# x turned as it lands, scale and attention biases moved behind the products: one layer of graph attention, linear attention and FFN on one core

## The chip, the cores and the metric

One core of one Trainium2 chip. The metric is the device time of one execution in microseconds; the kernel before takes 181.91 us (median of 3 runs). The engines are TensorE (PE; its weight loads are listed as PEld), VectorE (DVE), ScalarE (ACT), GpSimd (POOL) and SyncE (SP). SP issues nearly all transfers.

## The reference, cut to what matters

```python
xn = layernorm(x)                                  # x: 128 nodes x 768
# graph attention, layer 1: 8 heads of 768; layer 2: 1 head, input 6144
h = (xn @ W1).reshape(n, 8, 768)
e = leaky_relu((h . a_src)[src] + (h . a_dst)[dst], 0.2)   # 4096 edges
alpha = softmax of e over the edges of each dst
g = elu(segment_sum(h[src] * alpha, dst) + b1)
gnn = same layer on g with W2 (6144 x 768), + b2
# linear attention, 12 heads of 64, 256 features
q, k, v = xn @ qkv_w.T + qkv_b
q_p, k_p = relu(q @ proj_mat.T / 16) + 0.001, the same of k
mix = (q_p (k_p^T v)) / (q_p sum(k_p)) @ proj_w.T + proj_b
x = x + gnn + mix
x = x + gelu(layernorm(x) @ in_weight.T + in_bias) @ out_weight
```

Everything is float32.

## The kernel before

The weights are streamed once: 120 tiles of 128 x 768 (384 KB each), one per step, six steps for each of the groups in `ORDER` (line 36): h0 q k h1 v h2 h3 h4 h5 l0 h6 l1 h7 l2 ... l7 out. h0 to h7 are the heads of layer 1, q, k and v the attention's products, l0 to l7 the parts of layer 2, out the attention's projection. Step s is tile s. `FIRST[g]` and `LAST[g]` are a group's first and last step: h0 is steps 0 to 5, q 6 to 11, k 12 to 17, h1 18 to 23, v 24 to 29, h2 30 to 35.

A step is either *split* or *whole*. Split: ScalarE casts the tile to a rounded high part `w_hi` (line 352), VectorE subtracts it for the low part `w_lo` (line 542), and TensorE runs three passes of two matmuls of 384 columns (hi by hi, hi by lo, lo by hi; line 765). Whole (the steps in `WHOLE`): TensorE multiplies the tile in float32, and no other engine touches it. The accumulator banks `acc` alternate from group to group; `wk`, `small` and `plane` are the other banks of PSUM.

Tiles land in a ring of 12 buffers (`raw`); SP issues tile u once tile u - 12 is used up, and the small loads stand in the same queue behind the tile that a constant names (`ROWS_AFTER` and so on). ScalarE casts step i + 6 in its turn i, VectorE subtracts step i + 5 in its turn i. All other work is written into the same loop over i, in every engine: the tables `HEAD_AT` (for head 0), `BESIDE_AT` (heads 1 to 7) and `TAIL_AT` (layer 2) give for each stage how many steps behind the group's last step it stands; `PAIR_STARTS` gives the steps of the attention pairs. Each engine runs its instructions in order, so a stage that waits holds all that is behind it.

At the start, VectorE takes the statistics of x (lines 518 to 501), GpSimd raises the variance to -1/2 (line 333), VectorE writes the normalised x in three pieces (line 525), TensorE turns them (line 698) and ScalarE copies them out as `xT` (line 363). Before that TensorE runs 12 matmuls on ones (`keep_warm`, line 688). VectorE builds one-hots of the edges' ends in eight runs (line 509), five ahead of the low part of xT and three behind; TensorE counts the edges from them behind step 4 (line 776), 32 matmuls in bfloat16.

The biases of q, k, v are added by TensorE: a matmul of `pick`, which selects a row, with `row_parts`, which holds the bias rows in a high and a low part, closes each of these groups (`add_rows`, line 733). The products q and k are copied out by ScalarE (line 451), turned by TensorE (line 682, two steps behind the group), and copied into `qkT` (line 456).

Of the kernel before, what the change touches and what calls it, by code (L numbers as in the profile page):

```python
# [5 lines left out]
ALU = mybir.AluOpType  # L6
# [51 lines left out]
WHOLE = (0, 1, 2, 3, 4, 28, 41, 46, 63)  # L58
# [4 lines left out]
WARM_START = 12  # L63
# [5 lines left out]
STAGES = ("take scores row add_scores maximum exponent normalise "  # L69
          "scale_att turn_att turned_att aggregate add_b1 elu_exp elu hidden_hi hidden_lo").split()  # L70
# [36 lines left out]
def build_gps_layer(nc, x, src, dst, w1, w2, qkv, proj, vectors, b1, rows, pm, w_in, b_in, w_out, out):  # L107
    ctx = ExitStack()
    with ctx:
# [40 lines left out]
        pick = sb("pick", [P, 4, P], F32R)  # L150
# [15 lines left out]
        rstd = sb("rstd", [P, 1])  # L166
# [18 lines left out]
        xn = hf  # L185
# [28 lines left out]
        xn_ready, var_ready, pick_ready = sem("xn_ready"), sem("var_ready"), sem("pick_ready")  # L214
# [53 lines left out]
        def _(sp):  # L268
            sp.dma_start(x_sb[:, 0:HALF], x[:, 0:HALF]).then_inc(x_landed, 16)
            sp.dma_start(ends[:, 0, :], src).then_inc(edges_landed, 16)  # L270
# [4 lines left out]
            for u in range(LOADS):  # L275
# [37 lines left out]
        def _(pool):  # L313
            def pick_row(r):
                nc.gpsimd.tensor_scalar(pick[:, r, :], ones[:, :], ident[:, r:r + 1], ident[:, LOW + r:LOW + r + 1],
                                        ALU.mult, ALU.add).then_inc(pick_ready, 1)

# [11 lines left out]
            for r in range(2):  # L329
                pick_row(r)  # L330
            for n in range(2):
                pool.wait_ge(var_ready, n + 1)
                nc.gpsimd.tensor_tensor(rstd[:, :], vpe[:, :], minus_half[:, :], ALU.pow).then_inc(rstd_ready, 1)
                if n == 0:
                    for r in range(2, 4):
                        pick_row(r)
                    pool.wait_ge(pick_ready, 4)

                    nc.gpsimd.tensor_scalar(pick[:, 3, :], pick[:, 3, :].bitcast(F32), ident[:, ROWS - 1:ROWS],
# [6 lines left out]
        def _(act):  # L346
# [9 lines left out]
            act.dma_start(w_in_sb[:, :, :], w_in).then_inc(w_in_landed, 16)  # L356
# [13 lines left out]
            def take(c):  # L370
# [4 lines left out]
                nc.scalar.copy(halves(h[:, c % 2, :]), blocks(acc[BANK[g]])).then_inc(h_ready, 1)  # L375
# [34 lines left out]
            def elu_exp(c):  # L410
# [3 lines left out]
                nc.scalar.activation(et[:, :], yt[:, :], ACT.Exp, bias=minus_one[:, 0:1], scale=1.0).then_inc(elu_exp_ready, 1)  # L414

            def hidden_hi(c):
                act.wait_ge(elu_ready, c + 1)
                nc.scalar.activation(hid_hi[:, c * TB:(c + 1) * TB, :].rearrange("p t n -> p (t n)"), hf[:, :],
                                     ACT.Identity, bias=minus_one[:, 0:1], scale=1.0).then_inc(hid_hi_done, 1)
# [69 lines left out]
        def _(dve):  # L489
# [142 lines left out]
            for i in range(len(STEPS)):  # L632
                if i == LOW_ROWS_AT:
                    low_rows()
                if i == COUNTED_AT:
                    counts()
# [308 lines left out]
```

## Time and profile before

| | us |
|---|---|
| runs | 181.89, 181.91, 182.68; median 181.91 |
| profiled execution, device time | 181.65 |
| its span | 179.9 |
| TensorE, VectorE, ScalarE busy | 173.9, 159.3, 143.2 |
| moved by DMA | 55.75 MB, mean 310 GB/s |

The span is shorter than the device time by 1.75 us, which lies around it. A busy share is an average over stages, and matmuls are pipelined, so their durations overlap: the spacing of starts, not the duration, is what one costs. "Issue" in a chain is time in which an engine waited for nothing that is shown.

### The profile page before, as it was taken

Reading aid. Unit: us, or ns where it says so; the run is one execution under the profiler, and the core shown is the slowest. Engines: PE = TensorE matmul, PEld = TensorE weight load, DVE = VectorE, ACT = ScalarE, POOL = GpSimd, SP = SyncE. Lnnn points to the kernel's source line nnn. Section 1 sums busy time; section 2 is a strip of 40 time slices with the busy share of each in tenths; the row PEclk is TensorE's granted clock in tenths of the full one; section 3 lists DMA queues with packets and bytes.
Section 4 is the critical chain, followed back from the end, with each engine's and each line's share of the span. In section 5 each row is a group of like instructions: output and inputs, shape, how many; then the busy total and the mean of one; then the engine's idle time right before and its main releaser. Section 6 shows DMA issues by size and latency. Waiting matters only on the chain.

```text
span 179.9 us, 3056 instructions
## 1 busy us (share of the span) xinstructions
PE 173.9 (97%) x1055; PEld 160.5 (89%) x1055; DVE 159.3 (89%) x266; ACT 143.2 (80%) x252; POOL 6.9 (4%) x18
## 2 busy tenths in 40 slices
PE   7999999899999999999999999999999999999992
PEld 7769999798989987989989799999999999999760
DVE  3899996998999989999996999999999899999361
ACT  3149958987999986798988989987999999784631
POOL 7500000100000000000000000000000000000010
PEclk9999999999999999999999999999999999999999
DMA  5999999999999999989997399999999999920002
GB/s 148 326 400 402 405 368 385 402 408 397 402 406 404 342 342 380 359 297 287 409 399 308 78 347 384 318 261 390 342 284 292 342 391 409 396 97 0 0 0 87
DMA packets 20178, 55.75 MB, mean 310 GB/s; under 512 B 2778, under 2 KB 3642, under 8 KB 20164
## 3 DMA queue, kind: packets, MB, share of 16 engines
q1 hardware_dynamic: 19588, 55.02, 83.4%
q10 hardware_dynamic: 576, 0.56, 1.0%
q8 instruction: 8, 0.13, 0.3%
q14 instruction: 6, 0.05, 0.1%
HBM read 55.17 MB, written 0.39 MB: 309 GB/s over the span
## 4 chain that ended last, share of the span: by engine, by line
PE 78%; DMA 11%; DVE 3%; SPq 3%; ACT 2%; issue 1%; ACTq 0%
PE acc L765 59%; DMA raw<-in_w_dram 7%; PE wk L805 6%; DMA raw<-in_qkv_dram 4%; PE wk L815 4%; PE small L829 3%; SPq L286 2%; PE small L838 1%; DVE w_lo L542 1%; ACT w_hi L352 1%; PE wk L682 1%; PE small L891 1%; PE plane L797 1%; DVE hf L666 1%; PE plane L793 1%
## 5 line engine op out<-in xcount | busy, mean ns | idle before, releaser
L542 DVE TENSOR_TENSOR w_lo<-raw,w_hi 128x768 fp32r<-128x768 f32 x111 | 100.7, 951 | 4.8 <-ACT w_hi L352 4.6
L352 ACT CAST w_hi<-raw 128x768 fp32r<-128x768 f32 x111 | 90.7, 850 | 8.8 <-DMA raw<-in_qkv_dram 3.2
L765 PE MATMUL acc<-w_hi,xT_hi 128*128 128x384 f32 x114 | 32.0, 362 | 0.0
L765 PE MATMUL acc<-w_hi,xT_lo 128*128 128x384 f32 x114 | 29.2, 336 | 0.0
L765 PE MATMUL acc<-w_lo,xT_hi 128*128 128x384 f32 x114 | 29.1, 336 | 0.0
L765 PE MATMUL acc<-w_hi,hid_hi 128*128 128x384 f32 x96 | 25.7, 348 | 0.0
L765 PE MATMUL acc<-w_hi,hid_lo 128*128 128x384 f32 x96 | 24.4, 335 | 0.0
L765 PE MATMUL acc<-w_lo,hid_hi 128*128 128x384 f32 x96 | 24.4, 335 | 0.0
L765 PEld LDWEIGHTS acc<-w_hi,xT_hi 128*128 128x128 f32 x114 | 19.4, 189 | 2.3 <-issue 0.7
L765 PEld LDWEIGHTS acc<-w_hi,xT_lo 128*128 128x128 f32 x114 | 20.6, 188 | 0.0
L765 PEld LDWEIGHTS acc<-w_lo,xT_hi 128*128 128x128 f32 x114 | 20.6, 188 | 0.0
L573 DVE CUSTOM_DVE_ANT_0 dump<-h,vecs 128x768 f32<-128x768 f32 x18 | 17.2, 957 | 2.0 <-ACT h L375 1.2
L765 PEld LDWEIGHTS acc<-w_hi,hid_lo 128*128 128x128 f32 x96 | 17.3, 188 | 0.0
L765 PEld LDWEIGHTS acc<-w_lo,hid_hi 128*128 128x128 f32 x96 | 17.3, 188 | 0.0
L765 PEld LDWEIGHTS acc<-w_hi,hid_hi 128*128 128x128 f32 x96 | 16.5, 189 | 0.8 <-issue 0.7
L406 ACT ACTIVATE yt<-wk,b_sb 128x128 f32<-128x128 f32 x48 | 13.3, 386 | 0.4 <-PE wk L805 0.4
L765 PE MATMUL acc<-raw,xT 128*128 128x384 f32 x36 | 12.8, 493 | 0.1
L805 PE MATMUL wk<-attT,h 128*128 128x128 f32 x96 | 12.0, 275 | 0.0
L805 PEld LDWEIGHTS wk<-attT,h 128*128 128x128 f32 x96 | 11.8, 191 | 0.0
L765 PEld LDWEIGHTS acc<-raw,xT 128*128 128x128 f32 x36 | 6.4, 190 | 3.9 <-ACT xT L363 0.4
L375 ACT COPY h<-acc 128x768 f32<-128x768 f32 x9 | 7.2, 802 | 1.2 <-PE acc L765 1.2
L414 ACT ACTIVATE et<-yt,columns 128x768 f32<-128x768 f32 x8 | 7.9, 990 | 0.0
(122 smaller groups left out, 187.3 us busy)
## 6 DMA issues: line engine op xcount, KB each, us to landing
raw<-in_w_dram SPq DMA_DIRECT2D x96, 384.0 KB, 6.3
raw<-in_qkv_dram SPq DMA_DIRECT2D x18, 384.0 KB, 9.9
vecs<-in_vectors_dram SPq DMA_DIRECT2D x9, 768.0 KB, 6.4
raw<-in_proj_dram SPq DMA_DIRECT2D x6, 384.0 KB, 5.1
x_sb<-in_x_dram SPq DMA_DIRECT2D x1, 192.0 KB, 2.9
x_sb<-in_x_dram ACTq DMA_DIRECT2D x1, 192.0 KB, 3.2
out_dram<-yt ACTq DMA_DIRECT2D x1, 192.0 KB, 2.1
out_dram<-yt SPq DMA_DIRECT2D x1, 192.0 KB, 2.3
```

The source lines that it names most:

```text
L286: sp.dma_start(raw[:, u % RAW, :, :], weight_view(u)).then_inc(raw_landed[u % RAW], 16)
L352: nc.scalar.copy(w_hi[:, n % PARTS, :], raw_of(s)).then_inc(hi_done, 1)
L375: nc.scalar.copy(halves(h[:, c % 2, :]), blocks(acc[BANK[g]])).then_inc(h_ready, 1)
L406: last = nc.scalar.activation(yt[:, t * P:(t + 1) * P], block(wk, t), ACT.Identity, bias=b1_sb[:, c, t:t + 1], scale=1.0)
L414: nc.scalar.activation(et[:, :], yt[:, :], ACT.Exp, bias=minus_one[:, 0:1], scale=1.0).then_inc(elu_exp_ready, 1)
L542: nc.vector.tensor_tensor(w_lo[:, n % PARTS, :], raw_of(s), w_hi[:, n % PARTS, :].bitcast(F32), ALU.subtract).then_inc(lo_done, 1)
L573: return nc.vector.tensor_tensor_reduce(out=dump[:, :], in0=h[:, c % 2, :], in1=vecs[:, a, :], scale=1.0, scalar=0.0, op0=ALU.mult, op1=AL ...
L666: nc.vector.tensor_tensor(hf[:, c0:c1], acc[BANK[G_OUT]][:, a, 0:c1 - c0], x_sb[:, c0:c1], ALU.add).then_inc(res_ready, 1)
L765: last = nc.tensor.matmul(bank[:, a, 0:c1 - c0], left, right[:, c0:c1], start=opens and k == 0, stop=closes and k == len(passes) - 1)
L805: last = nc.tensor.matmul(block(wk, t), h[:, c % 2, cols], attT[:, :], start=True, stop=True)
L815: last = nc.tensor.matmul(wk[:, h, m * MF:(m + 1) * MF], pm_sb[rows_, m * P:(m + 1) * P], qkT[rows_, t, :, :].rearrange("p a n -> p (a n)" ...
L829: last = nc.tensor.matmul(small[:, h * P:(h + 1) * P], feats[:, h, k_at:k_at + P], feats[:, h, q_at:q_at + P], start=(m == 0), stop=(m == 1))
```

## The change

x is turned as it lands, not normalised. The mean is turned too (one more transpose, into `plane`), and VectorE subtracts it from the turned x, so `xT` is centred but not scaled; the scale (rstd) is applied where ScalarE copies out h, q, k and v. The biases of q, k and v no longer come from TensorE's row matmuls: three bias rows are loaded at the start and turned into columns (`att_bias`). Those of q and k are added in ScalarE's copies of the turned q and k, six activations in place of two copies each. That of v is added to the turned attention output, in its high and its low part. The rows of proj and b2 stay as they were, and are loaded behind step 47. Besides: 6 warm-up matmuls for 12; 10 whole steps for 9, at other places; the two score dots of a head are two stages; the constant -1 is given as a number; loads and stages move by a step or more.

```diff
-WHOLE = (0, 1, 2, 3, 4, 28, 41, 46, 63)
+WHOLE = (0, 1, 2, 3, 28, 38, 47, 48, 60, 64)
-WARM_START = 12
+WARM_START = 6
-HEAD_AT = dict(zip(STAGES, (1, 13, 17, 17, 16, 19, 17, 20, 22, 21, 24, 25, 26, 27, 29, 32)))
-BESIDE_AT = dict(zip(STAGES, (1, 2, 7, 7, 8, 8, 9, 10, 12, 11, 13, 14, 15, 16, 19, 21)))
-TAIL_AT = dict(zip(STAGES, (0, 1, 2, 1, 2, 3, 6, 5, 5, 5)))
+HEAD_AT = dict(zip(STAGES, (2, 13, 14, 17, 16, 16, 18, 17, 20, 23, 22, 24, 25, 26, 27, 30, 31)))
+BESIDE_AT = dict(zip(STAGES, (1, 2, 2, 7, 7, 8, 8, 9, 10, 12, 12, 13, 14, 15, 16, 19, 21)))
+TAIL_AT = dict(zip(STAGES, (0, 1, 1, 2, 1, 3, 3, 6, 5, 6, 5)))
-QK_TAKE, QK_TURN, QK_TURNED, V_TAKE = 0, 2, 2, 3
-PAIR_STARTS = (32, 45, 51, 57, 64, 70)
+QK_TAKE, QK_TURN, QK_TURNED, V_TAKE = 0, 2, 2, 2
+PAIR_STARTS = (32, 45, 51, 58, 64, 69)
-AO_TURN, AO_HI, AO_LO = (PAIR_STARTS[-1] + k for k in (12, 12, 13))
+AO_TURN, AO_HI, AO_LO = (PAIR_STARTS[-1] + k for k in (11, 12, 13))
-HOT_BEFORE_LO, HOT_BEHIND_LO = 5, 3
+HOT_BEFORE_LO, HOT_BEHIND_LO = 4, 4
-COUNT_AT, COUNTED_AT, SCALED_AT = 4, 10, 17
+COUNT_AT, COUNTED_AT, SCALED_AT = 3, 10, 18
-ROWS_AFTER, SMALLS_AFTER, VECS_AFTER, FIRST_VECS_AFTER = 6, 18, 13, 16
-ROW_SPLIT_AT, LOW_ROWS_AT = 2, 4
+ROWS_AFTER, SMALLS_AFTER, VECS_AFTER, FIRST_VECS_AFTER = 47, 23, 12, 18
+ROW_SPLIT_AT, LOW_ROWS_AT = 60, 61
+W_IN_AFTER, SUM_AT = 14, 13
...
 # SP's queue
-            sp.dma_start(ends[:, 0, :], src).then_inc(edges_landed, 16)
...
+                if u == 0:
+                    sp.dma_start(ends[:, 0, :], src).then_inc(edges_landed, 16)
+                if u == W_IN_AFTER:
+                    sp.dma_start(w_in_sb[:, :, :], w_in).then_inc(w_in_landed, 16)
...
 # ScalarE
-            act.dma_start(w_in_sb[:, :, :], w_in).then_inc(w_in_landed, 16)
+            act.dma_start(dump[0:3, :], rows[0:3]).then_inc(att_bias_landed, 16)
-            for k, (t0, t1) in enumerate(PIECES):
-                act.wait_ge(xT_psum, k + 1)
-                piece = small[:, 0:P] if k == 0 else wk[:, k - 1, 0:(t1 - t0) * P]
-                nc.scalar.copy(xT[:, t0:t1, :].rearrange("p t n -> p (t n)"), piece).then_inc(xT_f_ready, 1)
+            for a in range(2):
+                act.wait_ge(xT_psum, a + 1)
+                nc.scalar.copy(x_turned[:, a * HALF:(a + 1) * HALF], wk[:, a, 0:HALF]).then_inc(x_turned_ready, 1)
+            act.wait_ge(att_bias_psum, 1)
+            nc.scalar.copy(att_bias[:, :, :].rearrange("p t n -> p (t n)"), small[:, 0:3 * TB]).then_inc(att_bias_ready, 1)
...
-                        nc.scalar.copy(halves(qk[:, :]), blocks(acc[BANK[g]])).then_inc(qkv_ready, 1)
+                        nc.scalar.activation(halves(qk[:, :]), blocks(acc[BANK[g]]), ACT.Identity,
+                                             scale=rstd[:, 0:1]).then_inc(qkv_ready, 1)
...
-                        for a in range(2):
-                            last = nc.scalar.copy(qkT[:, 3 * a:3 * a + 3, n, :],
-                                                  wk[:, a, 0:HALF].rearrange("p (t n) -> p t n", t=3))
+                        for t in range(TB):
+                            last = nc.scalar.activation(qkT[:, t, n, :], block(wk, t), ACT.Identity,
+                                                        bias=att_bias[:, t, n:n + 1], scale=1.0)
...
 # VectorE
-            dve.wait_ge(rstd_ready, 1)
-            for t0, t1 in PIECES:
-                cols = slice(t0 * P, t1 * P)
-                nc.vector.tensor_scalar(xn[:, cols], x_sb[:, cols], mv[:, 0:1], rstd[:, 0:1],
-                                        ALU.subtract, ALU.mult).then_inc(xn_ready, 1)
+            for k, (t0, t1) in enumerate(PIECES):
+                if k == 0:
+                    dve.wait_ge(mean_psum, 1)
+                dve.wait_ge(x_turned_ready, 1 if t1 <= TB // 2 else 2)
+                nc.vector.tensor_tensor(xT[:, t0:t1, :], x_turned[:, t0 * P:t1 * P].rearrange("p (t n) -> p t n", n=P),
+                                        plane[:, 0:P].unsqueeze(1).broadcast_to([P, t1 - t0, P]),
+                                        ALU.subtract).then_inc(xT_f_ready, 1)
...
 # TensorE
-            turn_x(0)
-            turn_x(1)
+            for a, landed in enumerate((x_landed, x_landed_2)):
+                pe.wait_ge(landed, 16)
+                for t in range(3 * a, 3 * a + 3):
+                    last = nc.tensor.transpose(block(wk, t), x_sb[:, t * P:(t + 1) * P], ident[:, :])
+                last.then_inc(xT_psum, 1)
+            pe.wait_ge(mean_ready, 1)
+            nc.tensor.transpose(plane[:, 0:P], mv[:, 0:1].broadcast_to([P, P]), ident[:, :]).then_inc(mean_psum, 1)
+            pe.wait_ge(att_bias_landed, 16)
+            for t in range(TB):
+                last = nc.tensor.transpose(small[:, 3 * t:3 * t + 3], dump[0:3, t * P:(t + 1) * P], ident[0:3, 0:3])
+            last.then_inc(att_bias_psum, 1)
...
-                if rows_close:
-                    last = add_rows(g, bank)
...
-                if i == 0:
-                    turn_x(2)
```

## Rows read from the trace of the kernel before

**Rows 1.** The page, busy time of each engine (share of the span).

```profile
PE 173.9 (97%) x1055; PEld 160.5 (89%) x1055; DVE 159.3 (89%) x266; ACT 143.2 (80%) x252; POOL 6.9 (4%) x18
```

**Rows 2.** Windows: us, busy us by engine, granted clock, DMA share, GB/s.

```profile
10.00:15.00 5.00, 5.00 (x26) 3.20 (x25) 4.76 (x8) 2.67 (x4) 0.00 (x0) 1.00 1.03 402
...
34.16:170.00 135.84, 135.84 (x837) 1.00 0.87 319
```

**Rows 3.** Chain of waits in order of time: start, us, what.

```profile
20.81 11.75 DMA raw<-in_w_dram
...
33.31 0.80 ACT qk L451
...
35.04 3.13 PE acc L765 x18
...
45.97 0.35 PE acc L733 x2
46.32 1.34 PE wk L805 x12
```

**Rows 4.** Timeline of TensorE: start, us, operation, count, idle before.

```profile
1.15 5.20 PEld L688 LDWEIGHTS plane<-ones 128*128 128x128 f32 x24 [1.15 <-POOL ones L321]
...
6.60 0.42 PE L698 MATMUL small<-ident,hf 128*128 128x128 f32 x1
...
9.11 5.33 PE L765 MATMUL acc<-raw,xT 128*128 128x384 f32 x16
...
14.42 2.00 PE L776 MATMUL small<-scratch 128*128 128x128 bf16 x32
...
34.16 0.88 PE L682 MATMUL wk<-ident,qk 128*128 128x128 f32 x6 [0.68 <-ACT qk L451]
```

**Rows 5.** Timeline of VectorE over the first 14 us.

```profile
4.90 0.21 DVE L500 BATCH_NORM_AGGREGATE mv<-stats 128x2 f32<-128x12 f32 x1
...
7.30 3.15 DVE L509 TENSOR_TENSOR scratch<-column,endf 128x1024 bf16<-128x1024 bf16 x5
...
...
12.11 1.88 DVE L509 TENSOR_TENSOR scratch<-column,endf 128x1024 bf16<-128x1024 bf16 x3
```

**Rows 6.** Window of 2 to 3 us: us, granted clock, DMA share, GB/s.

```profile
2.00:3.00 1.00, 1.00 0.69 215
```

**Rows 7.** Timeline of ScalarE, casts that follow a landing.

```profile
13.43 0.83 ACT L352 CAST w_hi<-raw 128x768 fp32r<-128x768 f32 x1 [0.21 <-DMA raw<-in_qkv_dram]
...
14.65 0.83 ACT L352 CAST w_hi<-raw 128x768 fp32r<-128x768 f32 x1 [0.38 <-DMA raw<-in_qkv_dram]
...
27.03 0.84 ACT L352 CAST w_hi<-raw 128x768 fp32r<-128x768 f32 x1 [1.68 <-DMA raw<-in_qkv_dram]
28.24 0.84 ACT L352 CAST w_hi<-raw 128x768 fp32r<-128x768 f32 x1 [0.38 <-DMA raw<-in_w_dram]
...
29.73 3.68 ACT L352 CAST w_hi<-raw 128x768 fp32r<-128x768 f32 x4
```

**Rows 8.** Groups by form: operation, count, busy us, mean ns of one.

```profile
L542 DVE TENSOR_TENSOR w_lo<-raw,w_hi 128x768 fp32r<-128x768 f32 x111 | 100.7, 951 | 4.8 <-ACT w_hi L352 4.6
...
L406 ACT ACTIVATE yt<-wk,b_sb 128x128 f32<-128x128 f32 x48 | 13.3, 386 | 0.4 <-PE wk L805 0.4
...
L418 ACT ACTIVATE hid_hi<-hf,columns 128x768 fp32r<-128x768 f32 x8 | 7.7, 959 | 0.0
...
L375 ACT COPY h<-acc 128x768 f32<-128x768 f32 x9 | 7.2, 802 | 1.2 <-PE acc L765 1.2
```

**Rows 9.** Who waited for whom: us in total, times, longest.

```profile
ACT attT L397 <- PE plane L797: 5.1, 7, 1.2
```

**Rows 10.** DMA issues from 1.5 to 1.9 us: KB, us to landing.

```profile
raw<-in_w_dram SPq DMA_DIRECT2D x1, 384.0 KB, 5.6
```

**Rows 11.** Timeline of TensorE, the start of step 27.

```profile
42.30 0.51 PE L765 MATMUL acc<-w_hi,xT_hi 128*128 128x384 f32 x2
```

**Rows 12.** Timeline of VectorE, the low parts of steps 27 and 29.

```profile
40.99 1.82 DVE L542 TENSOR_TENSOR w_lo<-raw,w_hi 128x768 fp32r<-128x768 f32 x2
```

More of the change, by code:

```diff
@@ L374, in take @@
                     act.wait_ge(agg_psum, c - 1)
-                nc.scalar.copy(halves(h[:, c % 2, :]), blocks(acc[BANK[g]])).then_inc(h_ready, 1)
+                if c < HEADS:
+                    act.wait_ge(rstd_ready, 1)
+                    nc.scalar.activation(halves(h[:, c % 2, :]), blocks(acc[BANK[g]]), ACT.Identity,
+                                         scale=rstd[:, 0:1]).then_inc(h_ready, 1)
+                else:
+                    nc.scalar.copy(halves(h[:, c % 2, :]), blocks(acc[BANK[g]])).then_inc(h_ready, 1)
             def add_scores(c):
@@ L413, in elu_exp @@
                     act.wait_ge(elu_ready, c)
-                nc.scalar.activation(et[:, :], yt[:, :], ACT.Exp, bias=minus_one[:, 0:1], scale=1.0).then_inc(elu_exp_ready, 1)
+                nc.scalar.activation(et[:, :], yt[:, :], ACT.Exp, bias=-1.0, scale=1.0).then_inc(elu_exp_ready, 1)
             def hidden_hi(c):
@@ L418, in hidden_hi @@
                 nc.scalar.activation(hid_hi[:, c * TB:(c + 1) * TB, :].rearrange("p t n -> p (t n)"), hf[:, :],
-                                     ACT.Identity, bias=minus_one[:, 0:1], scale=1.0).then_inc(hid_hi_done, 1)
+                                     ACT.Identity, bias=-1.0, scale=1.0).then_inc(hid_hi_done, 1)
             def keep_att(t):
@@ L461, in _ @@
                     for a in range(2):
-                        last = nc.scalar.copy(v1[:, a * 6:a * 6 + 6, 0:MD],
-                                              acc[BANK[G_V]][:, a, 0:HALF].rearrange("p (h d) -> p h d", d=MD))
+                        last = nc.scalar.activation(v1[:, a * 6:a * 6 + 6, 0:MD],
+                                                    acc[BANK[G_V]][:, a, 0:HALF].rearrange("p (h d) -> p h d", d=MD),
+                                                    ACT.Identity, scale=rstd[:, 0:1])
                     last.then_inc(qkv_ready, 1)
@@ L466, in _ @@
                     act.wait_ge(aoT_psum, 1)
-                    nc.scalar.copy(halves(ao_hi[:, :]), blocks(wk)).then_inc(aoT_hi_done, 1)
+                    for t in range(TB):
+                        last = nc.scalar.activation(ao_hi[:, t * P:(t + 1) * P], block(wk, t), ACT.Identity,
+                                                    bias=att_bias[:, t, 2:3], scale=1.0)
+                    last.then_inc(aoT_hi_done, 1)
                 if i + LEAD_HI < len(STEPS) and SPLIT[i + LEAD_HI]:
@@ L628, in divide @@
                                         ALU.mult).then_inc(ao_ready, 1)
-            stages = {"scores": scores, "maximum": maximum, "normalise": normalise, "elu": elu, "hidden_lo": hidden_lo}
+            stages = {"scores": scores, "more_scores": more_scores, "maximum": maximum, "normalise": normalise, "elu": elu, "hidden_lo": hidden_lo}
             pair_stages = {"features": features, "divide": divide}
@@ L636, in _ @@
                     counts()
+                if i == SUM_AT:
+                    dve.wait_ge(w_in_landed, 16)
+                    nc.vector.tensor_reduce(w_sum[:, :], w_in_sb[:, :, :].rearrange("p t c -> p c t"), AXIS.X,
+                                            ALU.add).then_inc(w_sum_ready, 1)
+                if i == SUM_AT + 4:
+                    dve.wait_ge(sums_psum, 1)
+                    nc.vector.tensor_copy(w_total[:, :], plane[:, 0:HID]).then_inc(w_total_ready, 1)
                 if i == SCALED_AT:
@@ L657, in _ @@
                     dve.wait_ge(aoT_hi_done, 1)
-                    nc.vector.tensor_tensor(halves(ao_lo[:, :]), blocks(wk), halves(ao_hi[:, :].bitcast(F32)),
-                                            ALU.subtract).then_inc(aoT_lo_done, 1)
+                    for t in range(TB):
+                        cols = slice(t * P, (t + 1) * P)
+                        last = nc.vector.scalar_tensor_tensor(out=ao_lo[:, cols], in0=block(wk, t), scalar=att_bias[:, t, 2:3],
+                                                              in1=ao_hi[:, cols].bitcast(F32), op0=ALU.add, op1=ALU.subtract)
+                    last.then_inc(aoT_lo_done, 1)
                 if i + LEAD_LO < len(STEPS) and SPLIT[i + LEAD_LO]:
@@ L728, in add_rows @@
             def add_rows(g, bank):
-                pe.wait_ge(pick_ready, 5)
+                pe.wait_ge(pick_ready, 2)
                 pe.wait_ge(row_parts_ready, 1)
                 for a, (c0, c1) in enumerate(parts_of(g)):
-                    last = nc.tensor.matmul(bank[:, a, 0:c1 - c0], pick[:, {G_Q: 0, G_K: 1, G_V: 2, G_OUT: 3}[g], :],
-                                            row_parts[:, c0:c1], start=(g == G_OUT), stop=(g != G_OUT))
-                return last
+                    nc.tensor.matmul(bank[:, a, 0:c1 - c0], pick[:, :], row_parts[:, c0:c1], start=True, stop=False)
             def step(s, parts=(0, 1)):
@@ L741, in step @@
                 ends_here = j == GROUPS[g][2] - 1
-                rows_close = ends_here and g in (G_Q, G_K, G_V)
-                closes = ends_here and g != G_OUT and g not in G_L2_PARTS[:-1] and not rows_close
+                closes = ends_here and g != G_OUT and g not in G_L2_PARTS[:-1]
                 if j == 0:
```

69 lines of the change are left out of this document (32 added, 37 removed).

## The prediction, made before the changed kernel ran

> **What bounds the kernel now.** I read the page first. TensorE is busy for 97% of the span, VectorE for 89%, ScalarE for 80% [rows 1]. The table of windows then shows TensorE busy for every bit of 34.16 to 170.00 us [rows 2]. In the chain of waits in order of time, everything from 34.16 to the last product is TensorE's, and a short tail follows [rows 3]. Inside that stretch only work taken off TensorE shortens the kernel. Ahead of it the chain is a transfer: a weight tile issued at 20.81 lands at 32.55, ScalarE casts it, copies the k product (33.31, 0.80 us), and TensorE's turn of k starts at 34.16. TensorE stood 0.68 us for it [rows 4]. By the order written in the code, that cast is step 22's (ScalarE's loop at i=16, i+6), and the k copy stands at i=17 behind it. So the end is the landing of step 22's tile, plus 1.6 us, plus TensorE's work after the turn. Anything earlier counts only if it moves that landing, or if it makes TensorE later than the copy.
>
> The timelines of the first 16 us give the rest: six more warm-up matmuls than will be left, the normalised x turned in pieces, the first four whole steps behind step 0 from 9.11, the edge count at 14.42 [rows 4], VectorE's one-hots done at 13.99 [rows 5].
>
> **Work on TensorE behind the turn of k.**
> - The bias rows of v go: 45.97, 0.35 us [rows 3]. Gain 0.35. (Those of q and k, as large, go ahead of the turn, where TensorE has slack: no direct gain.)
> - Whole steps. Four whole steps and w_in's sum (some 0.15) lie between 9.11 and 14.42, 1.29 us a step [rows 4]; 18 matmuls, three split steps, take 3.13 us, 1.04 each [rows 3]. A whole step costs 0.25 us more. Behind the turn were 28, 41, 46, 63; now 28, 38, 47, 48, 60, 64: two more. Loss 0.50. In exchange VectorE loses two subtractions of 0.95 and ScalarE two casts of 0.83 [rows 7].
> - The proj and b2 rows stay, only their split moves from steps 2 and 4 to 60 and 61: about as much again on either engine, about what one of those wholes gives back. The attention output's turn is 2 steps earlier, its cast becomes six activations. Six with a bias on the same shape run 0.277 us apart (13.3 us for 48), so 1.66 for one of 0.83; VectorE's one subtraction of 0.95 becomes six. A sixth of 0.95 is 0.16 and the activation's 128 columns cost 0.28, so 0.95 to 1.7 in all [rows 8]. The turned bank's next user is head 7's aggregation, ten steps on, and the parts themselves are read by the last group alone: nothing on the path. If the two engines had no room there it would be that difference, 0.8.
> - Head scores are cut in two stages, turned attention is fetched one stage later. ScalarE waited 5.1 us in seven waits for that turn [rows 9]; a 0.85 us cast now fills this. TensorE's aggregation then comes one step (1.04) after the turn, and the fetch lasts 0.27. Zero, 0.1 to 0.3 per head if ScalarE is late. On SP's queue the vectors' loads of later heads move one tile earlier, in front of one tile more while SP waits for the previous head's scores. From 34.16 on the engines are busy 0.87 of the time with transfers [rows 2], so the stream has room to be late. Zero; 0.5 if head 1's load, the one within the full stretch, comes late.
>
> Together +0.15 us.
>
> **The landing of step 22's tile.** The DMA engines move 402 GB/s over 10 to 15 us [rows 2]: the stream is full, so bytes ahead of step 22 are time. ScalarE's early casts start as tiles land, which times them. A tile of 384 KB (393,216 bytes) at 402 GB/s takes 0.98 us. What changes:
> - The two loads of the rows, between steps 6 and 7, go to step 47. The casts of 6 and 7 start at 13.43 and 14.65, the second when its tile lands [rows 7]: 1.22 apart, so 0.24 is won.
> - pm and b1 go from behind step 18 to behind 23. Step 17 to 18 is 27.03 to 28.24, and step 19 is cast at 29.73 [rows 7] (I take 0.1 off, since the qkT copies came before it): 2.6 us for two tiles, 0.65 over 1.96. Won for steps 19 to 23.
> - Vectors of head 0 go from behind 16 to behind 18, still ahead of 22. Zero.
> - w_in (144 KB) goes from the start to behind step 14: its bytes at 400 GB/s are 0.37 us, but it ran when the stream was not full: 215 GB/s over 2 to 3 us [rows 6], at which it is 0.68. Net 0 to 0.3 won; I take 0.2.
> - The first tile is issued at 1.23 in place of 1.70, and src behind it. The engines are only 0.69 busy from 2 to 3 us [rows 6], so 0 to 0.31 is won; I take 0.2.
> Sum 0.9 to 1.5; I take 1.3. Against it, the k copy gains a scale operand. A 768-column copy lasts 0.80, a 768-column activation with a column operand 0.96 [rows 8]: +0.15. The turn of k starts at 34.16 - 1.3 + 0.15 = 33.0.
> The Trainium skill, "ScalarE: Activation LUTs", section "What ACT_TABLE_LOAD costs", gives about 93 ns for each per-partition operand; by it alone the turn would start 0.06 us earlier. The rows differ by more, and I keep them.
>
> **Is TensorE there by 33.0?** Start: x lands as now, its six turns need no statistics, two copies (some 0.5 each) follow, the mean is known at 5.11 [rows 5], its turn (0.42, as the first one at 6.60 [rows 4]) is there by 5.65, and VectorE's three subtractions end at 6.9. Their 768 columns are 0.95 by the plain subtraction [rows 8], and I take 0.15 more for each start. Now xT is complete only behind turn_x(2), at 9.1. The turned bias rows wait for a 9 KB load behind dst on ScalarE's queue; six turns at the warm-up's 0.21 [rows 4] are 1.3 at most, at the warm 0.11 of [rows 3] 0.7, all ahead of step 0, which the first tile covers. Step 0 needs the first tile too, which now lands 5.6 us after 1.70 [rows 10], at 7.3: so the earlier x brings only what that tile brings. I put step 0 at 6.6. Four whole steps end at 11.8, without turn_x(2), 0.3 us of the stream. The edge count then waits for VectorE: endf, four one-hot runs (0.63 each, 3.15 for five), the low part of xT (0.95), four more, begun at 6.95, end at 13.2 (13.99 now, with w_in's reduction between, which has gone to step 13) [rows 5]. Count 1.8 (the row's 2.00 less the drain), so step 4 starts at 15.0. Sixteen split steps, the turn of q (six of the 0.11, 0.6) and w_in's sum (0.1) put TensorE at the turn of k at 32.4, 0.6 before the copy. The copy bounds, as it does now.
>
> **After it.** The k copies into qkT become six activations, 1.66 for two of 0.48: ScalarE is 0.7 later at 36 us; its casts of steps 25 to 27 stand behind it, VectorE's low parts behind these, TensorE behind them. The narrowest place that I find is step 27: its low part, the first of two from 40.99, ends at 41.94 and TensorE comes at 42.30 [rows 11, 12]. VectorE's chain (scaled, two dots, lows 23 to 27) begins some 1.0 earlier, if pm and b1 are there by 33.3. Zero to 0.4 us of wait; I take 0.1.
> Sum: -1.15 (turn of k) + 0.15 + 0.1 = -0.9. The profiled execution took 181.65 with a span of 179.9, so 180.75; the median of the runs is 0.26 above it, 181.0. I say 180.9, since ScalarE loses the column operand on sixteen 768-column activations (bias -1.0), by the same two forms up to 0.15 each, in the chain that feeds VectorE's narrow places. A change of 0.5% (0.91 us) is about what can be told from none: the forecast sits just beyond it.
>
> **Rivals.**
> A. As above, 180.9, own range 180.5 to 181.5: 0.48.
> B. The gain is eaten by the feeding engines: the DMA gives only 0.9 (low ends), and ScalarE's six qkT copies or late pm and b1 make TensorE wait 0.4 at steps 25 to 27. -0.75 + 0.15 + 0.4 = -0.2, 181.7. For it: slack 0.36 at step 27 [rows 11, 12]. Against: VectorE's own work begins earlier with the tile. 0.27.
> C. Slower: the clock. The warm-up matmuls are 24 halves in 5.2 us, 0.217 each, where the 128-column halves of an aggregation take 0.112 (12 in 1.34) [rows 3, 4]: TensorE ran at 1.2 GHz until the first turn at 6.60 (0.42 us [rows 4]) and at 2.4 in the whole steps from 9.11 on. That was after 5.5 us without a break. Now six matmuls end near 3.8, and turns with gaps follow. Each whole step at 1.2 costs 1.29 more. With k cold steps TensorE reaches the turn of k at 32.4 - 1.4 + 1.29 k: the wait for the one-hots (1.4) and the copy (0.6) hide 1.5 such steps, and from 2.2 on the gain is gone. With all four it is 36.2, 2.0 behind 34.16, and with the 0.15 of work 183.9 to 184.1; with three, 182.8. 0.11.
> The Trainium skill, "TensorE: Matmul & The Clock Gate", Part 4 (PE-mode transpose), says that transposes do not count as work that lifts the clock; by it the turns of x would not help, and the rise would come only during the whole steps. No run here has yet shown which of the two holds.
> D. The stream wins 1.8 or more, the copy comes at 32.5 and TensorE itself bounds: -1.7 + 0.15 = -1.5, 180.3. 0.14.
>
> **Numbers.** Three quarters of A, and D: faster 0.50. A quarter of A, and B: same 0.39. C: slower 0.11. The range leaves C out and reaches over D and B, with their unknown ends: 180.0 to 182.2.
>
> **What would show it.** The turn of k at 33.0 behind a ScalarE copy that waited for step 22's cast; no idle TensorE after it; step 0 near 6.6, the count near 13.2, behind a one-hot. Wrong if warm-up spacing (0.21) is still seen in the third whole step, if TensorE waits for low parts after the turn, or if the cast of step 22 starts within 0.7 us of 32.58.

## The result, and the profile after

The change made the kernel slower: 182.69 us against 181.87 for the kernel before (medians of 22 runs each, side by side on the same chips), ratio 1.004 with a 95% interval of 1.0024 to 1.0056. The prediction, 180.9 and faster, has the wrong sign, and the time lies above its range. The profiled execution took 182.54 us with a span of 180.8, which is 0.9 more than the profiled one before.

The page of the kernel after, busy time by engine (for [rows 1]), and the shares of its chain by engine:

```profile
PE 172.3 (95%) x1042; PEld 157.2 (87%) x1042; DVE 159.4 (88%) x270; ACT 145.3 (80%) x264; POOL 5.4 (3%) x15
...
PE 62%; DVE 16%; DMA 13%; ACT 5%; issue 2%; ACTq 0%; DVEq 0%
```

TensorE is busy for 1.6 us less, and the end comes later. More than all of that is the warm-up, 2.93 us in place of 5.49, which lies ahead of the path. Behind the turn of k it has a little more to do, and it now waits there where it did not. The chain says the same. Before, it was TensorE's without a break from 34.16 on, down to the tail [rows 3]; now VectorE and ScalarE hold 21% of the span. To find the places I set the start of each step beside the same step of the kernel before, in the timelines of TensorE:

| place | after minus before, us |
|---|---|
| step 0 | -0.80 |
| steps 20 to 27, behind the turn of k | -0.61 |
| step 30, behind v's rows and the aggregation of head 0 | -0.43 |
| steps 66 and 76, behind two more whole steps | 0.0 |
| step 89 | -0.10 |
| step 90, behind the turn of head 7's scores | +0.33 |
| steps 91 to 119, behind head 7's aggregation | +0.86 |

Three places cost time. The turn of k comes 0.6 us earlier where 1.15 was forecast (in this execution; below it varies); 0.5 is lost at head 0's aggregation, near 45 us; 1.0 at head 7's, near 138 us. The rest is as in the prediction: v's bias rows gave 0.35 (so head 0's aggregation cost 0.53: the wait of 0.28, and 0.26 because its matmuls take 1.60 in place of 1.34), the two whole steps about 0.4 (0.5 forecast).

**The start.** Timeline of TensorE after, to be read beside [rows 4] (start, us, operation, count, idle before):

```profile
1.16 2.64 PEld L709 LDWEIGHTS plane<-ones 128*128 128x128 f32 x12 [1.16 <-POOL ones L324]
3.99 1.17 PE L717 MATMUL wk<-ident,x_sb 128*128 128x128 f32 x6
5.30 0.32 PE L720 MATMUL plane<-ident,mv 128*128 128x128 f32 x1
...
6.16 0.53 PE L723 MATMUL small<-ident,dump 3*128 3x3 f32 x6 [0.54 <-DMA dump<-in_rows_dram]
6.62 5.43 PE L785 MATMUL acc<-raw,xT 128*128 128x384 f32 x16
...
12.94 2.00 PE L795 MATMUL small<-scratch 128*128 128x128 bf16 x32 [0.89 <-DVE scratch L517]
...
33.55 0.87 PE L703 MATMUL wk<-ident,qk 128*128 128x128 f32 x6 [0.87 <-ACT qk L458]
```

Step 0 starts at 6.62 (6.6 forecast) and the count at 12.94 (13.2). The whole steps follow each other by 1.29, the first of them too: TensorE is at its higher level, 2.4 GHz, in all of them, after a warm-up of half the length; that is not so in every execution (rival C below). Step 0's number is right and its reason is not: the first tile, which was to set it, landed at 5.75, and TensorE stood 0.54 us for the bias rows of q, k and v (`dump`), which landed at 6.12. At the turn of k TensorE stands 0.87 us for ScalarE's copy, so that copy still bounds, as before [rows 4].

**Place 1, the turn of k.** Timeline of ScalarE after, the casts of tiles 21 and 22 and the k copy:

```profile
30.41 0.84 ACT L353 CAST w_hi<-raw 128x768 fp32r<-128x768 f32 x1 [0.16 <-DMA raw<-in_w_dram]
31.86 0.84 ACT L353 CAST w_hi<-raw 128x768 fp32r<-128x768 f32 x1 [0.61 <-DMA raw<-in_w_dram]
...
32.60 0.89 ACT L458 ACTIVATE qk<-acc,rstd 128x768 f32<-128x768 f32 x1
```

Tile 22 is cast 1.45 us behind tile 21, where a full stream brings one in 0.98. It landed at 31.84; before, at 32.55 [rows 3]. The windows of the same stretch show the hole (us, granted clock, DMA share, GB/s):

```profile
28.00:30.00 2.00, 1.00 1.04 403
30.00:32.00 2.00, 1.00 1.09 291
32.00:34.00 2.00, 1.00 1.02 383
```

The engines are full, yet move 291 GB/s. The 256-wide matrix pm and b1 are on the way then, in rows of 1,024 and 192 bytes, and the 3,072-byte packets of the weight tiles take some 155 to 185 ns beside them (the median of each half microsecond from 30.5 to 32) instead of 125. They stand behind tile 23 in SP's queue, *after* tile 22, and delay it all the same.

Part of the late landing is this execution's. The kernels e1, e2 and e5 below have the same loads up to there, and their tile 22 landed at 31.20, 31.62 and 31.25, 1.37, 1.18 and 1.19 us behind tile 21. So of the four executions none reached the full stream's spacing, and the mean landing is 31.48, 1.07 before that of the kernel before.

**Place 2, head 0's aggregation.** ScalarE after, then TensorE after:

```profile
43.61 1.79 ACT L353 CAST w_hi<-raw 128x768 fp32r<-128x768 f32 x2 [1.55 <-DMA raw<-in_w_dram]
45.31 0.26 ACT L404 COPY attT<-plane 128x128 f32<-128x128 f32 x1
```

```profile
44.01 0.27 PE L816 MATMUL plane<-ident,att 128*128 128x128 f32 x1
...
45.62 1.60 PE L824 MATMUL wk<-attT,h 128*128 128x128 f32 x12 [0.28 <-ACT attT L404]
```

The turned attention is in PSUM before 44.3. Its fetch (`attT`) now stands behind the cast of tile 32, which waits until 44.55 for the landing; so it starts at 45.31 and TensorE waits. Before, the aggregation began at 46.32 with no wait [rows 3]. The chain after names the same link (start, us, what):

```profile
37.49 7.06 DMA raw<-in_w_dram
...
44.59 0.72 issue
45.31 0.27 ACT attT L404
...
45.62 1.60 PE wk L824 x12
```

**Place 3, head 7.** Chain after, from the attention output's parts to head 7's aggregation:

```profile
128.69 0.87 ACT ao_hi L478 x3
...
130.18 1.64 DVE ao_lo L677 x6
131.82 2.60 DVE w_lo L551 x3
134.43 0.20 DVE score L597
134.64 0.87 DVE w_lo L551
135.51 0.87 DVE hid_lo L618
136.38 0.20 DVE score L603
136.62 0.18 DVE columns L605
136.82 0.02 ACT att L398
...
137.85 0.83 ACT w_hi L353
138.69 0.17 ACT attT L404
138.90 1.60 PE wk L824 x12
```

The low part of the attention output takes VectorE 1.64 us for the one subtraction of 0.95, the high part takes ScalarE 1.71 for 0.86. From there VectorE has no gap until head 7's softmax, which comes late, and head 7's aggregation waits for it. The kernel before has no such wait.

### The profile page after: what moved, and what is told of

Its sections match the earlier page's. It is cut to its first block, busy times and chain, and to the rows that moved or that the text cites. A ratio compares the mean times of both kernels' runs of the same rounds, so it can differ in the third digit from the quotient of the medians.

```text
span 180.8 us, 3045 instructions
## 1 busy us (share of the span) xinstructions
PE 172.3 (95%) x1042; PEld 157.2 (87%) x1042; DVE 159.4 (88%) x270; ACT 145.3 (80%) x264; POOL 5.4 (3%) x15
## 4 chain that ended last, share of the span: by engine, by line
PE 62%; DVE 16%; DMA 13%; ACT 5%; issue 2%; ACTq 0%; DVEq 0%
PE acc L785 46%; DMA raw<-in_w_dram 11%; DVE w_lo L551 7%; PE wk L824 5%; PE wk L834 4%; PE small L848 3%; DVE scratch L517 3%; ACT w_hi L353 2%; DMA x_sb<-in_x_dram 2%; PE small L857 1%; DVE dump L579 1%; DVE ao_lo L677 1%; ACT yt L413 1%; PE small L910 1%; ACT ao_hi L478 1%
## 5 line engine op out<-in xcount | busy, mean ns | idle before, releaser
L551 DVE TENSOR_TENSOR w_lo<-raw,w_hi 128x768 fp32r<-128x768 f32 x110 | 99.5, 951 | 4.8 <-ACT w_hi L353 4.7
L785 PE MATMUL acc<-w_hi,xT_hi 128*128 128x384 f32 x112 | 30.7, 354 | 0.0
L785 PE MATMUL acc<-w_hi,xT_lo 128*128 128x384 f32 x112 | 28.6, 335 | 0.0
L785 PE MATMUL acc<-w_lo,xT_hi 128*128 128x384 f32 x112 | 28.5, 335 | 0.0
L785 PE MATMUL acc<-raw,xT 128*128 128x384 f32 x40 | 14.2, 491 | 0.0
L785 PEld LDWEIGHTS acc<-raw,xT 128*128 128x128 f32 x40 | 7.2, 190 | 3.7 <-issue 0.2
L618 DVE SCALAR_TENSOR_TENSOR hid_lo<-hf,hid_hi 128x768 fp32r<-128x768 f32 x8 | 7.6, 953 | 0.0
L612 DVE SCALAR_TENSOR_TENSOR hf<-et,yt 128x768 f32<-128x768 f32 x8 | 7.6, 952 | 0.0
```

The costliest lines, as they stand in the source:

```text
L551: nc.vector.tensor_tensor(w_lo[:, n % PARTS, :], raw_of(s), w_hi[:, n % PARTS, :].bitcast(F32), ALU.subtract).then_inc(lo_done, 1)
L612: nc.vector.scalar_tensor_tensor(out=hf[:, :], in0=et[:, :], scalar=1.0, in1=yt[:, :], op0=ALU.min, op1=ALU.max).then_inc(elu_ready, 1)
L618: nc.vector.scalar_tensor_tensor(out=hid_lo[:, at, :].rearrange("p t n -> p (t n)"), in0=hf[:, :], scalar=-1.0, in1=hid_hi[:, at, :].rearr ...
L785: last = nc.tensor.matmul(bank[:, a, 0:c1 - c0], left, right[:, c0:c1], start=opens and k == 0, stop=closes and k == len(passes) - 1)
```

## The experiments

"Before" was timed beside them on the same chips: 181.74 us next to the first four, 181.78 next to e5 to e8, 182.00 next to e9 to e12. Each has twelve executions, e10 eight; each ratio is to the kernel before, with its 95% interval.

**e1_fetch: the turned attention fetched as before (place 2).**

```diff
-HEAD_AT ...: turn_att 23, turned_att 22
+HEAD_AT ...: turn_att 22, turned_att 21
-BESIDE_AT ...: turned_att 12
+BESIDE_AT ...: turned_att 11
```

> The changed kernel with the fetch of the turned attention put back to where it was (in front of the cast of the same turn; for head 0 turn and fetch one step earlier). Theory (order): the changed kernel's TensorE stood before head 0's aggregation at 45.0 us because the fetch stands behind a cast that waited for tile 32, and before head 7's at 138.5 because it stands behind a cast. Expected: the first wait gone (0.4 to 0.5 us), the second reduced to under 0.1 (0.2 less), the turn of head 7 still late by 0.3 to 0.4; time 0.4 to 0.7 us below the changed kernel, 182.0 to 182.3. Rival (load): VectorE and ScalarE are simply too full behind step 30, whatever the order, and the wait moves to the next low part or score: no change, 182.7.

Measured: 182.93, ratio 1.0057 [1.0034, 1.0079]. A miss: both waits for the fetch are gone (head 7's turn is still waited for, 0.38, as expected), but the time is no lower, as the rival had it. Timeline of TensorE:

```profile
44.55 1.50 PE L824 MATMUL wk<-attT,h 128*128 128x128 f32 x12
...
49.69 1.13 PE L834 MATMUL wk<-scratch,pm_sb 64*128 64x256 f32 x8 [0.37 <-ACT yt L413]
...
126.92 0.85 PE L703 MATMUL wk<-ident,scratch 128*128 128x128 f32 x6 [0.51 <-ACT yt L413]
```

The aggregation starts 1.07 us earlier than in after's profile, 0.64 of it because the turn of k came earlier in this execution. Then TensorE waits 0.37 at 49.69 and 0.51 at 126.92, both for the six activations `yt` that stand behind casts of ScalarE. The waits at place 2 are real, but taking them away alone wins nothing: what was won was lost again at the next stage that stands behind a cast.

**e2_aolate: the attention output's turn and parts moved from behind steps 80 to 82 to 105 to 107 (place 3).**

```diff
-AO_TURN, AO_HI, AO_LO = (PAIR_STARTS[-1] + k for k in (11, 12, 13))
+AO_TURN, AO_HI, AO_LO = (PAIR_STARTS[-1] + k for k in (36, 37, 38))
```

> The changed kernel with the attention output's turn and its high and low parts 25 steps later (turns 105 to 107 in place of 80 to 82), everything else as it is. Theory (place): the six activations and VectorE's 1.64 us stand in front of head 7's scores and make its turn late; away from there the waits at 136.6 and 138.5 us go, 0.8 to 0.95 us; the wait at 45 stays. 181.8 to 182.0. Rival (load): the work itself is too much for engines with 1.3 to 2 us of lead over TensorE at steps 98 to 108, and TensorE waits for low parts there instead, by 0.5 us or more: 182.5 or above.

Measured: 181.73, ratio 0.9998 [0.9976, 1.002]; the profiled executions differ from after's by 0.8. Head 7 in TensorE's timeline, with no wait:

```profile
136.22 0.27 PE L816 MATMUL plane<-ident,att 128*128 128x128 f32 x1
...
137.39 1.50 PE L824 MATMUL wk<-attT,h 128*128 128x128 f32 x12
```

This one line takes back all that the change had lost against the kernel before.

**e3_smalls: pm and b1 behind tile 26, VectorE's scaled features of head 0 behind step 22 (place 1).**

```diff
-SCALED_AT 18, SMALLS_AFTER 23
+SCALED_AT 22, SMALLS_AFTER 26
```

> The changed kernel with pm and b1 loaded behind tile 26 in place of 23, and the scaling of them 4 turns later. Theory (small packets): queued behind tile 23, their small packets already held up tile 22, which came 1.45 us behind tile 21; now tile 22 comes 0.98 behind 21, lands near 31.35, and the turn of k starts near 33.0 in place of 33.5. The time falls by 0 to 0.5 us (182.2 to 182.7), fully only if no wait behind it gives the time back. Rival (own pace): the gap of tile 22 is something else in the stream (an instruction fetch), and stays: turn of k at 33.5, 182.7.

Measured: 182.30, ratio 1.0023 [0.9996, 1.0049]. Windows of the stream, then ScalarE's cast of tile 22, then TensorE's turn of k:

```profile
30.00:32.00 2.00, 1.00 1.04 406
32.00:34.00 2.00, 1.00 1.05 320
```

```profile
31.34 0.84 ACT L353 CAST w_hi<-raw 128x768 fp32r<-128x768 f32 x1 [0.16 <-DMA raw<-in_w_dram]
```

```profile
33.03 0.87 PE L703 MATMUL wk<-ident,qk 128*128 128x128 f32 x6 [0.36 <-ACT qk L458]
```

The hole moves to 32:34, and tile 22 comes 0.99 behind tile 21, where the four executions with the old place show 1.18 to 1.45. In all seven profiles of the changed kernel with pm and b1 behind tile 26 the spacing is 0.96 to 0.99 (e3, e4, e6, e7, e10, e11, e12). So the small packets do delay the tile ahead of them, by 0.2 to 0.5 us. The turn of k is at 33.03, the prediction's 33.0. The time is 0.3 to 0.4 below after's, which is within the noise of the two. That the landing itself (31.32) is 0.5 earlier than in after's profile is in part the execution.

**e4_all3: the edits of e1, e2 and e3 together.**

> The three edits together. If the three waits are what was lost: -0.45 (aggregation of head 0) - 0.9 (head 7) - 0.4 (turn of k) = -1.8 against the changed kernel, 180.9 to 181.2, which is the time forecast at first. If the load decides: 182.2 or more.

Measured: 181.51, ratio 0.9986 [0.9962, 1.001]: a miss. The turn of k came 1.58 earlier than in the kernel before, and TensorE stood further on:

```profile
45.12 1.60 PE L824 MATMUL wk<-attT,h 128*128 128x128 f32 x12 [0.72 <-ACT attT L404]
...
50.53 1.13 PE L834 MATMUL wk<-scratch,pm_sb 64*128 64x256 f32 x8 [0.54 <-ACT yt L413]
```

The chain there is a transfer again, tile 35, with ScalarE's `yt` behind its cast:

```profile
37.68 10.29 DMA raw<-in_w_dram
...
48.74 1.66 ACT yt L413 x6
```

The stream runs at some 400 GB/s until about 55 us (399 over 40 to 50, 408 over 50 to 55). In the profiles of these kernels tile 35 lands between 46.6 and 48.2, whatever is reordered ahead of it; before, at 47.18. In this profile, what TensorE had won it gave back in front of stages that stand behind the casts of tiles 31 to 35.

**e5_ao_one: place 3 again, at the old place, with one cast and one subtraction for the attention output. It leaves out v's bias.**

```diff
-for t in range(TB): last = nc.scalar.activation(ao_hi[... t ...], block(wk, t), ACT.Identity, bias=att_bias[:, t, 2:3], scale=1.0)
+nc.scalar.copy(halves(ao_hi[:, :]), blocks(wk))
-for t in range(TB): last = nc.vector.scalar_tensor_tensor(out=ao_lo[:, cols], in0=block(wk, t), scalar=att_bias[:, t, 2:3], ...)
+nc.vector.tensor_tensor(halves(ao_lo[:, :]), blocks(wk), halves(ao_hi[:, :].bitcast(F32)), ALU.subtract)
```

> The changed kernel with the attention output's high and low parts made by one ScalarE cast and one VectorE subtraction, as before the change; it leaves out the bias of v. Place in the order as in the changed kernel (turns 80 to 82). Theory (VectorE's six): the 0.7 us longer low part, plus its wait for the 0.85 us longer high part, is what reaches head 7's scores: the turn of head 7 is waited for no more (0.36 gone), the aggregation behind it still for 0.2; time 0.4 to 0.7 below the changed kernel, 182.0 to 182.3. Rival (place): it is the earlier place of the turn, beside head 7's scores, that costs, however long the parts take: 182.5 to 182.7.

Measured: 181.66, ratio 0.999 [0.9972, 1.0007]; head 7's aggregation no longer waits. VectorE in this kernel, and in after:

```profile
129.94 0.95 DVE L672 TENSOR_TENSOR ao_lo<-wk,ao_hi 128x768 fp32r<-128x768 f32 x1
```

```profile
130.18 1.64 DVE L677 SCALAR_TENSOR_TENSOR ao_lo<-wk,att_bias,ao_hi 128x128 fp32r<-128x128 f32 x6 [0.19 <-ACT ao_hi L478]
```

It gives as much as e2 (1.0 at the end, more than the 0.4 to 0.7 expected), with the parts where they were. So the cause is the six instructions for one, at a place just ahead of head 7's softmax: the earlier turn by itself costs nothing, and away from there (e2) the six cost nothing that shows. Which of the two engines it is was not taken apart, as e5 shortens both.

**e6_best: the edits of e2 and e3; e12_best_again: the same kernel next to e9 to e11.**

> The changed kernel with the late attention output (turns 105 to 107) and pm and b1 behind tile 26; the fetch stays as changed. Theory (full stream): the transfers are full until about 50 us, so tile 32 and 35 land at 44.1 and 47.0 whatever is moved ahead of them; the turn of k comes at 33.0, the wait before head 0's aggregation (0.3) stays, and of the 0.5 gained at the turn of k some 0.5 is kept, as in the run with pm and b1 alone. With the late attention output: 181.2 to 181.5, 0.3 to 0.6 below the kernel before. Rival (the gain of one is lost to the other, as with the three edits together): 181.6 to 181.8.

> The best kernel once more, on the chip of the two above, as their yardstick: turn of k between 32.7 and 33.5 as tile 22 lands between 31.0 and 31.8; 181.0 to 181.5.

Measured: 181.26, ratio 0.9961 [0.994, 0.9983], and 181.16, 0.9959 [0.9933, 0.9986]. Three lines of constants turn 0.4% slower into 0.4% faster. In the first profile the aggregation of head 0 waits 0.19, in the second 0.69: the landings near 45 us differ between executions.

**e10_best_order: e6, with the fetch one stage earlier for head 0 and b1's addition one step earlier.**

```diff
-HEAD_AT ...: turn_att 23, turned_att 22, add_b1 25
+HEAD_AT ...: turn_att 22, turned_att 21, add_b1 24
```

> The best so far (late attention output, pm and b1 behind 26) with, for head 0 alone, the turned attention fetched before the cast of tile 32 and b1 added before the cast of tile 35. Theory (order): both casts wait for transfers at 44 and 47 us, so TensorE's wait before head 0's aggregation (0.2 to 0.3) goes and the attention features are not held at 49: 0.2 to 0.4 less, 180.9 to 181.1. Rival: ScalarE now waits for TensorE in front of those casts, and the wait comes back at a low part or at head 1's aggregation: 181.3, no change.

Measured: 180.72, ratio 0.9933 [0.991, 0.9957]; no wait at either place:

```profile
44.82 1.50 PE L824 MATMUL wk<-attT,h 128*128 128x128 f32 x12
...
49.51 1.13 PE L834 MATMUL wk<-scratch,pm_sb 64*128 64x256 f32 x8
```

The lowest median of all, below both kernels. It is 0.44 below e12, the same kernel without the two moves on the same chip; with eight and twelve executions that is at the edge of the noise. It fits e1, where `yt` took the wait over: here both stages move. But it also leaves the fetch of heads 1 to 7 as changed, where e1 and e4 move it, so the runs make this account likely and do not show it.

**e7_best_wholes: e6 with the eight whole steps (0, 1, 2, 3, 28, 41, 46, 63).**

> The same with the whole steps 0 to 3, 28, 41, 46, 63: two fewer behind the turn of k, 0.50 us less on TensorE, and 1.9 us more for VectorE. If VectorE's lead there (2 us and more at steps 42 to 80) carries it: 0.5 below the kernel with ten, 180.7 to 181.0, the lowest of all. If VectorE has no room, TensorE waits for low parts near steps 42 to 50 or 86 to 105, and it is the same as with ten or above, 181.3 to 182.

Measured: 181.28, ratio 0.9967 [0.9944, 0.9989], the same as e6 within some 0.4 us. The two extra whole steps cost TensorE about 0.4 in the step table, but that is not there in the medians, and neither are waits for low parts. In its profile tile 21, up to which all is as in e6, landed at 30.80 against 30.06, and the turn of k was only 0.68 earlier than before, so the profile cannot settle it.

**e11_best_warm12: e6 with 12 warm-up matmuls for 6.**

> The best so far with 12 warm-up matmuls, so that x is turned from 6.4 us on in place of 3.95 and step 0 begins near 8.3 in place of 6.3. Theory (the stream sets the first 33 us): the edge count waits for VectorE's one-hots, which move with xT, 1.5 to 2 us later; TensorE had to wait 0 to 0.5 for the k copy in any case, so 1.0 to 1.7 us of it shows at the end: 182.3 to 183. Rival (the start is hidden altogether, up to the turn of k): 181.3. This tells what the earlier x is worth.

Measured: 181.76, ratio 0.9991 [0.9974, 1.0009], against 181.16 of the same kernel with six on the same chip (e12): 0.6 us, at the edge of the noise, and between what the two theories expected. x is turned at 6.44 instead of 4.08 in e12, the count slips, and the turn of k is where it is in the kernel before:

```profile
6.44 0.86 PE L717 MATMUL wk<-ident,x_sb 128*128 128x128 f32 x6
...
14.73 2.00 PE L795 MATMUL small<-scratch 128*128 128x128 bf16 x32 [1.37 <-DVE scratch L517]
```

There TensorE itself comes last: ScalarE's copy of k ends at 33.27 and the turn starts at 34.18. So without the short warm-up the early turn of x brings little. Its other side, a clock that may rise late, is taken up below (rival C).

**e8_before_smalls: the kernel before with pm and b1 behind tile 26. e9_before_order: the same, with the sum of head 0's scores and its exponent one step earlier.**

```diff
-SCALED_AT 17, SMALLS_AFTER 18
+SCALED_AT 22, SMALLS_AFTER 26
-HEAD_AT ...: add_scores 17, exponent 19      (e9 alone)
+HEAD_AT ...: add_scores 16, exponent 18      (e9 alone)
```

> The kernel before with one edit: pm and b1 loaded behind tile 26 in place of 18, their scaling five turns later. Tile 22 lands 0.65 earlier. Theory (full stream): the 0.68 us in which TensorE stood at the turn of k is most of what the loads' order can give; turn at 33.5, and 0.5 to 0.65 us less at the end unless a wait for tiles 32 to 35 takes it back: 181.1 to 181.4. Rival: VectorE's dots and low parts at steps 23 to 27 (lead 0.36 at 27) take it back in TensorE waits: 181.7.

> The kernel before with pm and b1 behind tile 26 as in the earlier run, and besides head 0's exponent and add_scores one turn earlier on ScalarE, as in the changed kernel, so that they stand in front of the casts of 29 and 27. Theory (a cast that waits for its tile holds what is behind it): the 1.4 us wait at step 27 goes, as the exponent no longer stands behind the cast of tile 29; the turn of k stays at 33.5, and 0.4 to 0.65 us remain at the end: 181.2 to 181.4, without any of the new arithmetic. Rival (VectorE is full there): TensorE still waits 0.5 us or more at step 27, 181.8 or above.

Measured: e8 182.14, ratio 1.0019 [0.9999, 1.004], a miss; e9 181.52, ratio 0.9963 [0.9942, 0.9985]. In e8 the turn of k came at 33.40, 0.76 earlier. Then TensorE showed this wait, and ScalarE ahead of it:

```profile
43.03 0.62 PE L765 MATMUL acc<-w_hi,xT_hi 128*128 128x384 f32 x2 [1.37 <-DVE w_lo L542]
```

```profile
39.92 0.84 ACT L352 CAST w_hi<-raw 128x768 fp32r<-128x768 f32 x1 [0.86 <-DMA raw<-in_qkv_dram]
40.67 0.40 ACT L387 ACTIVATE expo<-score,columns 128x128 f32<-128x128 f32 x1
```

The exponent stands behind the cast of tile 29, which waited for its landing; VectorE waits for the exponent, its low parts stand behind, and TensorE waits 1.37 at step 27. With the exponent ahead of that cast (e9) the wait is gone, and the 0.66 gained at the turn is kept to the end of the profiled execution (span 179.2 against 179.9; the medians differ by 0.5). So the load order plus two stages, without any of the new arithmetic, give 0.37%.

## Why the prediction was wrong

*Nothing on the path, for the attention output's parts.* This is the step that failed most. It named the longer instructions (1.66 for 0.83, 0.95 to 1.7), and then put them at nothing, because the parts are read by the last group only and the bank by head 7 ten steps on. It asked who reads the result, not what stands behind the instruction on the two engines. Behind it VectorE had no gap until head 7's softmax. The step table puts it at 0.96 us, and e2 and e5, from two sides, give all of it back: medians 0.96 and 1.03 below after's. The condition that the prediction wrote down, "if the two engines had no room there it would be that difference, 0.8", is the case that came.

*Zero, 0.1 to 0.3 per head if ScalarE is late, for the fetch one stage later.* About 0.5 at head 0 in the step table, though e1, which moved the fetch back alone, did not win it in the time. The 1.04 us between the turn and the aggregation was to hold a cast of 0.85 and a fetch of 0.27, which was tight already, and the cast there waits for a transfer. The room seen from 34 us on (the engines 0.87 busy with transfers [rows 2]) was a mean over 136 us; up to 50 us the stream is full, and ScalarE's casts of tiles 31 to 35 follow their landings.

*Tile 22's landing, 1.3 earlier.* It was 0.71 in after's profile, below the prediction's low end of 0.9, and 1.07 in the mean of the four executions with these loads. The item for pm and b1 was wrong in kind: their 0.65 was counted as won for tile 22 once they stood behind tile 23, but small transfers that follow in the queue slow the one ahead, by 0.2 to 0.5. With them behind 26 it lands between 30.87 and 31.77 in six profiles (e3, e4, e6, e7, e10, e12), on average at 31.25, 1.3 before the one profile of the kernel before: the size that was forecast is there once they are out of the way.

*Scale operand, 0.15.* A 768-column copy of ScalarE with the scale column takes 0.889 to 0.910 where the plain one takes 0.802 [rows 8]; and `hid_hi`, which lost its column, went from 0.959 to 0.883. Groups by form, after:

```profile
L379 ACT ACTIVATE h<-acc,rstd 128x768 f32<-128x768 f32 x8 | 7.3, 910 | 0.0
```

An operand costs 0.08 to 0.11, and 0.15 was taken. The Trainium skill, "ScalarE: Activation LUTs", section "What ACT_TABLE_LOAD costs", gives about 93 ns for each per-partition operand; the trace agrees.

*The wait near step 27, 0.1.* There is none: TensorE comes there without a stop. Rival B had the right kind of mechanism, the feeding engines eating the gain, but at the wrong places and with the wrong size. e8 shows that its place can bite when something delays the exponent.

*What held.* The count at 12.94 behind a one-hot, the copy of k as the bound, v's rows, the cost of two whole steps in TensorE's order. Step 0 at 6.62 against 6.6 is luck, as said above. D did not come: the stream did not win 1.8.

*Rival C, the clock.* It did not come in after's profile, and did in others. The column of the granted clock prints 1.00 over the start of every profile, so the level is read from the spacing. After's warm-up matmuls follow each other by 0.22, which is the lower level, 1.2 GHz. Its six turns of x take 1.17 us from 3.99 on, between the 1.51 of e2, e3, e5, e10 and e12 and the 0.86 of e11, so the rise to 2.4 GHz came during them, and all four whole steps run at the pace of the later ones, 5.43 us for the sixteen matmuls. In e2, e5 and e10, with the same instructions up to there, those sixteen took 7.26 to 7.42: about one and a half whole steps ran at 1.2 GHz. TensorE in e5:

```profile
6.60 7.41 PE L779 MATMUL acc<-raw,xT 128*128 128x384 f32 x16
...
33.32 0.82 PE L697 MATMUL wk<-ident,qk 128*128 128x128 f32 x6
```

The count then starts at 13.58 to 13.84 with no wait for a one-hot, and TensorE no longer waits at the turn of k. Where the copy bounds, the turn starts 0.05 to 0.06 us behind the copy's end (after, e3); it starts 0.42 behind in e5, 0.13 in e10, 0.06 in e2. So three of the ten profiles with six warm-up matmuls have the mechanism, and it cost 0 to 0.4 us in them, since most of it is hidden, as the prediction reckoned for 1.5 cold steps. With twelve (before, e8, e9, e11) no whole step was cold. What it adds to the medians is open. The Trainium skill, "TensorE: Matmul & The Clock Gate", Part 4 (PE-mode transpose), says that transposes do not count towards the rise. In after's profile the rise came while they ran, behind 2.93 us of warm-up matmuls, and in e2, e5 and e10 only in the whole steps; whether the turns counted, no run here shows.

Added up from the step table: -0.61 at the turn of k (forecast -1.15), -0.35 for v's rows and about +0.4 for the whole steps (forecast +0.15 together), +0.53 for head 0's aggregation (forecast 0), -0.10 up to step 89, +0.96 at head 7 (forecast 0). That is +0.8 to +0.9; the last steps stand at +0.86, the medians differ by 0.8. With the full 1.15 at the turn of k the sum would still be +0.3: the two stages that were costed at nothing decide the sign.

*Open.* All three edits together (e4) show no more than two of them (e6; medians 0.23 and 0.52 below their kernels before, a difference within the noise), and in e4's execution tile 35 landed at 47.97, later than in most profiles of the changed kernel (46.58 in e6, 47.87 in e11); the runs do not say whether the order or the execution does that. How much of e3's gain comes from the landing and how much from VectorE's scaled features, moved with it, was not taken apart. Whether eight or ten whole steps are better is open within 0.4 us (e7).

## What to carry to other kernels

When an instruction gets longer or is cut in pieces, ask what stands behind it on its own engine, not who reads its result. A stage put behind one that waits for a transfer inherits that wait; and a gain in front of a stream that is full lasts only until the next landing on the path, so look at the landings of the next twelve tiles before adding it up. Much of what could be won here was in load order and stage order: three lines of constants were worth 0.8% on it, and three others 0.37% on the kernel before. And look at more than one profile before a term of half a microsecond is called there or not.

## What the runs showed of the hardware

- 1,024- and 192-byte rows in flight take the stream from 403 to 291 GB/s while the DMA engines stay full, and delay a transfer that was issued ahead of them by 0.2 to 0.5 us (spacing 1.18 to 1.45 in four profiles, 0.96 to 0.99 in seven with these loads three tiles later).
- The same loads, issued in the same order, land tile 21 at 30.06 in one execution (e6) and 30.80 in another (e7). That is as much as a term of the sum, and enough to move a wait from one stage to the next.
- After the same six warm-up matmuls and turns, TensorE's rise from 1.2 to 2.4 GHz came ahead of the first whole step in seven profiles, and some way into the whole steps in three (5.43 to 5.79 us against 7.26 to 7.42 for sixteen matmuls).
- Six operations on 128 columns cost 1.64 (VectorE) and 1.71 (ScalarE), one on 768 columns 0.95 and 0.86.
